# Flamingo layer: moving the third part of the early keys to VectorE, reordering one ScalarE copy, and moving TensorE's wait for the last queries

### What does this kernel compute?

```python
# x (32, 112, 256), ctx (32, 375, 128); 16 heads of 16; 8 experts of 1024, capacity 896 tokens
h = layernorm(x)
q = h @ Wq + bq;  k = ctx @ Wk + bk;  v = ctx @ Wv + bv
attn = softmax(q_h @ k_h.T / 4)              # per batch and head, 112 x 375
x = x + tanh(g_xattn) * ((attn @ v_h) @ Wo + bo)
S = sigmoid(layernorm(x) @ Wg).T;  G, I = top_k(S, 896)      # per expert
out = (gelu(xn[I] @ W1 + b1) @ W2 + b2) * G
x = x + tanh(g_ffn) * scatter_add(out, I)
```

### What does the change do?

The steps `j` = 1 to 4 make the third part of their keys in another way. Before, TensorE subtracted the second part from the bank (`keys(kb, 0, 2)`, `keys(kb, 1, 2)`) and ScalarE rounded what was left at the start of the next step. Now VectorE makes it with `k_third`, within the same step, behind `q_low(j, 0)` and `q_low(j, 1)`. ScalarE makes the second part of half `t = 1` ahead of the copy of the transposed context instead of behind it. TensorE's wait for the last parts of the queries moves from ahead of the loop over `m` to item `u = 3` of its first step, ahead of the first product into `pM[0]`.

```diff
@@ scalar, in each early step j
-                if 2 <= j <= EARLY_K + 1:
-                    for t in range(2):
-                        k_part(j - 2, t, 2)
                 q_piece(j, 0, 0)
...
                 q_piece(j, 1, 1)
+                if kb is not None:
+                    k_part(kb, 1, 1)
                 if j < 4:
                     ct_copy(j)
-                if kb is not None:
-                    k_part(kb, 1, 1)
@@ vector, in each early step j
                 maxima(5, 6)
                 q_low(j, 0)
+                if 1 <= j <= EARLY_K:
+                    k_third(j - 1, 0)
                 maxima(6, 8)
                 if j == 6:
                     max_parts(0)
                 q_low(j, 1)
+                if 1 <= j <= EARLY_K:
+                    k_third(j - 1, 1)
@@ tensor, keys(b, t, part)
                 else:
                     pe.matmul(bank[:, 0:LK], negb[:], kp[b % 2][:, part - 1, t, 0:LK], start=False, stop=True,
-                              skip_group_check=True).then_inc(k_ready[t], 1 if b < EARLY_K else 2)
+                              skip_group_check=True).then_inc(k_ready[t], 2)
@@ tensor, in each early step j
                 q_rest(j, 2, 0)
                 if kb is not None:
-                    keys(kb, 0, 2)
                     keys(kb, 1, 1)
...
                 q_rest(j, 2, 1)
-                if kb is not None:
-                    keys(kb, 1, 2)
-            for t in range(2):
-                pe.wait_ge(q_cut[t], 3 * G)
             for m in range(FIRST, LAST):
...
                     if u == 3:
                         maxima_of(m + 2, 13)
+                    if u == 3 and m == FIRST:
+                        for t in range(2):
+                            pe.wait_ge(q_cut[t], 3 * G)
                     if u == 3 and live(m + 2):
                         bank_free(m, A_PIECES, 3)
                         values(m + 2, 0)
```

### What did one profiled run look like?

How to read it: one execution, slowest core, us unless ns; L and a number is a source line. 1 busy time by engine, 2 the same in 40 slices (tenths; PEclk the granted TensorE clock), 3 DMA queues, 4 the chain that set the end, 5 groups by cost and what they waited for, 6 DMA issues and landing times. The chain is left out here.

```text
span 920.7 us, 22337 instructions
## 1 busy us (share of the span) xinstructions
PE 840.8 (91%) x8400; PEld 673.9 (73%) x8400; DVE 697.1 (76%) x1892; ACT 579.9 (63%) x1259; POOL 236.1 (26%) x212
## 2 busy tenths in 40 slices
PE   5898999999999999999999304999999999999995
PEld 3555778778777777777777203888888989888885
DVE  7787898898888888889886685887686767664542
ACT  2766776776776776776766112849484766747471
POOL 5750000000000000000000242076464656644404
PEclk9999999999999999999999555999999999999998
DMA  7735675575675576575531301353516253543203
GB/s 192 186 87 115 138 172 141 144 172 139 146 171 139 146 174 146 136 176 147 118 81 33 114 0 39 106 147 72 132 47 137 51 131 58 137 114 82 35 6 41
DMA packets 96212, 104.64 MB, mean 114 GB/s; under 512 B 11745, under 2 KB 92273, under 8 KB 96113
## 3 DMA queue, kind: packets, MB, share of 16 engines
q1 hardware_dynamic: 84128, 88.50, 38.3%
q0 software_dynamic: 10752, 14.69, 9.1%
q10 hardware_dynamic: 1232, 0.12, 0.1%
HBM read 39.60 MB, written 14.68 MB: 59 GB/s over the span
## 5 line engine op out<-in xcount | busy, mean ns | idle before, releaser
L432 DVE TENSOR_REDUCE a_nm<-a_pS 112x1 f32<-112x375 f32 x512 | 265.2, 541 | 50.4 <-PE a_pS L689 46.9
L287 ACT ACTIVATE a_P<-a_pT 128x448 f32<-128x448 f32 x258 | 139.4, 548 | 62.4 <-PE a_pT L683 61.3
L689 PE MATMUL a_pS<-a_kst,a_qst 96*112 96x375 bf16 x512 | 154.1, 331 | 4.3 <-DVE a_nm L432 1.9
L1641 PE MATMUL e_p<-w2hl,e_hh 128*128 128x512 f32 x440 | 156.9, 397 | 0.0
L683 PEld LDWEIGHTS a_pT<-a_qst,a_kst 98*128 98x128 bf16 x1536 | 109.9, 98 | 41.2 <-issue 10.9
L683 PE MATMUL a_pT<-a_qst,a_kst 98*128 98x112 bf16 x1536 | 133.1, 212 | 2.2 <-ACT a_P L287 1.3
L1643 PE MATMUL e_p<-w2hl,e_hl 128*128 128x256 f32 x440 | 122.9, 279 | 0.0
L1147 POOL MEMSET r_factors<- 128x1 f32 x12 | 0.5, 103 | 457.4 <-POOLq L62 457.2
L1435 POOL DMA_INDIRECT out_dram<-e_y,e_idx x56 | 89.4, 1596 | 110.6 <-ACT e_y L1474 104.6
L1521 DVE TENSOR_TENSOR e_hl<-e_hid,e_hh 128x384 fp32r<-128x384 f32 (+1 forms) x128 | 77.8, 623 | 48.9 <-ACT e_hh L1467 41.3
L1641 PEld LDWEIGHTS e_p<-w2hl,e_hh 128*128 128x128 f32 x440 | 82.5, 187 | 18.6
(11 more groups left out here) (236 smaller groups left out, 1553.9 us busy)
## 6 DMA issues: line engine op xcount, KB each, us to landing
a_kst<-a_kp SPq DMA_DIRECT2D x192, 192.0 KB, 3.5
w<-in_L_ffn_W_dram SPq DMA_DIRECT2D x16, 1024.0 KB
a_qst<-a_qp SPq DMA_DIRECT2D x96, 112.0 KB, 3.6
a_craw<-in_ctx_dram SPq DMA_DIRECT2D x32, 128.0 KB
a_room<-in_x_dram SPq DMA_DIRECT2D x8, 448.0 KB, 5.8
a_xb<-in_x_dram SPq DMA_DIRECT2D x32, 112.0 KB, 2.9
out_dram<-a_x SPq DMA_DIRECT2D x32, 112.0 KB, 1.9
xn_scratch<-a_x SPq DMA_DIRECT2D x32, 112.0 KB, 2.1
```

What stands on the lines that cost most here:

```text
L287: act.activation(P[(4 * b + quad) % 3][:, c, :], pT[u % 2][:, 0:4 * LQ], ACT.Exp).then_inc(exp_done, 1)
L432: dve.tensor_reduce(nm[:, h:h + 1], pS[h % 2][0:LQ, 0:LK], AXX, ALU.max, negate=True).then_inc(s_used, 1)
L689: pe.matmul(pS[h % 2][0:LQ, 0:LK], q_of(b, slice(0, ROWS), h), kst[b % 4][0:ROWS, h, 0:LK], start=True, stop=True).then_inc(s_ready, 1)
L1641: pe.matmul(p2[g % 2][:], hh[:, f, rows], T.w2hl[r % 2][:, f].rearrange("p q d -> p (q d)"), start=(f == 0), stop=(f == 7), skip_group_che ...
```

### How fast was the old version?

| | value |
|---|---|
| time, median of 3 runs | 921.13 us (920.87 to 923.66) |
| profiled execution, its own time | 922.48 us |
| span of its profile | 920.7 us |
| mean granted TensorE clock | 0.963 of full |
| TensorE busy, 15 to 29, 29 to 43, 43 to 57 us (14 us each) | 13.11, 12.71, 12.22 us |
| VectorE busy, the same | 11.66, 9.41, 11.31 us |
| ScalarE busy, the same | 8.87, 10.45, 8.94 us |
| first product of steps 2, 3, 4, 5 starts at | 27.79, 35.65, 43.50, 51.64 us |
| TensorE busy, 71 to 90 us | 16.27 of 19 us |
| TensorE busy, 200 to 440 us | 240.00 of 240 us |

### Did it help?

The kernel needs nearly the same time, 0.30% less.

| | before | changed kernel |
|---|---|---|
| median of 20 runs each, taken together | 922.63 us (920.82 to 926.34) | 920.73 us (917.89 to 922.97) |
| ratio, changed to before | | 0.9970, 95% interval 0.9958 to 0.9982 |
| span of the profiled execution | 920.7 us | 920.0 us |

The changed kernel is 0.3% faster: 922.63 x 0.0030 = 2.8 us by the ratio, 1.9 us by the medians. The two profiled executions differ by only 0.7 us, so the trace must be read by stretches.

A forecast was written before the change was run, and what follows sets the result against it. TensorE's order was taken to pace the early steps, with a loop through ScalarE and VectorE, and TensorE to bound the loop behind. 921.1 - 0.4 (early steps) - 1.1 (loop start) = 919.6 us, range 917.6 to 921.8.

The forecast's parts named there:

- the two places of the gain: Early steps, net 0.4 us, and the start of the loop over `m`, about 1.1 us.
- the early steps: Steps before the loop: about 1.1 us gained in three, step 5 about 0.7 us later, net 0.4 us.
- the start of the loop: TensorE's 1.58 us wait for VectorE's last query part: about 1.1 us of it stays gained.
- the wait and the subtraction: End of steps 1 to 3: 0.81 us wait and 0.33 us subtraction go; by TensorE alone 1.1 us per step.
- a loop over VectorE: Early steps: copies, query parts and third parts end 8.9 us behind step start; loop closes in about 7.4 us, against 7.85.
- the discount on top of it: Early steps: VectorE's idle 1.40 us nearly used up, statistics later, so only 0.3 to 0.45 us per step counted.
- Step 5's start: Step 5 waits for all early keys cut, about 0.7 us later relative to step 4's start.
- The wait ahead of the loop: TensorE works during the 1.58 us; about 1.1 us kept, the rest lost to row maxima and exponentials.
- The way to the other side: VectorE sets early steps, steps 2 to 5 grow about 0.6 us each: 922.0 us; slower by over 0.3%: 0.07.
- the bound of slower: Whole kernel: slower by over 0.3%, given 0.07; 922.0 us was called hardly beyond it.
- a gain beyond 0.3%: Whole kernel: needs the full 1.1 us of three steps and the full 1.58 us; chance 0.22.
- The chance of 0.71: Whole kernel: chance given to a time within 0.3% of before.

### Why was the prediction right, and where it was not?

The prediction was 919.6 us from a median of 921.13, that is 1.5 us less, with a range of 917.6 to 921.8 us. Measured were 920.73 us against 922.63 in the same series, a ratio of 0.9970 (0.9958 to 0.9982). The direction, the range and the two places of the gain were right. The sum came close in part by luck: it took 0.4 us from the early steps, where about 1.3 were measured, and 1.1 us from the start of the loop, where 0.78 were measured. These are 2.1 us at full clock, and the two errors partly cancel.

**The main cause** of the gain is two waits of TensorE that went away. First, at the end of each of the early steps 1 to 3 TensorE stood 0.81 us for a part of the keys that ScalarE made behind a copy. With ScalarE's order alone changed, those steps took 7.26, 7.16 and 7.16 us, where they took 8.03, 7.86 and 7.85, and the stretch from the start of step 1 to the first output copy took 68.35 us, where it took 70.13. Second, the wait for the last queries ahead of the loop: with it alone moved, the first exponential came 0.77 us earlier. With both and without the third parts on VectorE the stretch took 67.42 us, 2.7 us less, and the kernel measured 0.9965 of before (0.9948 to 0.9983). The loop behind keeps it: from the first exponential to the first output copy every kernel took 13.61 or 13.62 us, and from there to the last output copy the kernel before took 417.08 us (89.89 to 506.97) and the kernel with both parts 417.08 too (87.55 to 504.63). So attention lasts to about 507 us in these traces, and not to about 460 as the description of the kernel before has it. Each of the two parts by itself is too small for the timed runs: 0.9982 (0.9959 to 1.0004) for the order, 0.9983 (0.9966 to 1.0001) for the late wait. There the traces decide.

**Which part of the change does it.** The prediction took the wait and the subtraction (0.33 us) away together and priced the third parts on VectorE; it never asked what the reordered copy does alone. The runs show that it does the whole of it: the 0.48 us of the copy and the 0.22 us of waiting ahead of it are the 0.70 us by which a step shortens. Taking the subtraction away as well brought nothing on top: with it kept, steps 2 and 3 took 7.16 us, and with it gone 7.25. The third parts on VectorE take the same wait away by another road (steps of 7.25 us with them alone). Beside the order they add nothing and cost: 69.59 us less 1.54 us for the fallen clock is 68.05 us for the changed kernel, against 67.42 without them, 0.6 us. The runs' times don't resolve this (0.9970 against 0.9965, with intervals that overlap); the traces do.

**The early steps' loop.** The prediction closed a loop over VectorE at 7.4 us and then counted only 0.3 to 0.45 us per step, 1.1 us in three. The loop itself was right: VectorE's last third part ended 8.8 us behind its step's start (8.9 forecast), the next step's keys product started 0.11 us behind it (43.40 us, the third part ending at 43.29) and 1.7 us into that step, and the steps took 7.25 us. The term was mis-sized by the discount on top of it: steps 1 to 3 took 21.50 us in the changed kernel, where they took 23.74, 2.2 us less. Some 0.2 us of step 1 vary between traces of the same code (8.03 us before, 7.85 with only the later wait moved).

**Step 5's start.** The prediction put it 0.7 us later against the start of step 4; it came 0.9 us later (9.04 us, where it was 8.14). TensorE waits there for all early keys, and VectorE makes its last third part behind two query parts. This is the price of the third parts.

**The wait ahead of the loop.** The prediction kept 1.1 of 1.58 us; 0.78 us were kept in the changed kernel. It named the cause of the loss (row maxima): TensorE then stood 0.49 us for a score bank, and two products that had taken 0.50 us took 0.82, as the second waited again.

**The way to the other side, and the bounds.** The prediction's other way was that steps 2 to 5 each grow by about 0.6 us as VectorE's statistics come late. Steps 2 and 3 shortened by 0.6 us, step 4 grew by 0.9, and step 5 at full clock took 8.45 us, where it took 8.42. Two of its bounds were wrong by its own numbers. It called 922.0 us hardly beyond the bound of slower, but 0.3% above 921.13 is 923.9 us. It said that a gain beyond 0.3% needs the full 1.1 us of three steps and the full 1.58 us; these give 3.3 + 1.58 - 0.7 = 4.2 us, and 0.3% is 2.8 us. The chance of 0.71 for a time within 0.3% can't be judged by this result: the interval of 0.9958 to 0.9982 lies on both sides of that bound, and the 2.1 us of the traces (70.13 less 68.05) are 0.23%.

**The clock.** The prediction didn't foresee it. In the changed kernel's trace TensorE was busy for 0.68 of the 2 us from 48 to 50 us, stood 1.67 us until 50.76, and then ran at 1.2 GHz for about 3 us; four matmuls took 3.32 us instead of 1.74, and the step 1.5 us more. With the third parts alone the same happened, 1.7 us; with the order and the third parts changed and the wait for the last queries left ahead of the loop, TensorE stood 1.65 us at this place, and the clock stayed up. None of the four traces whose wait there was 0.82 us shows a fall. The Trainium skill, page "TensorE: Matmul & The Clock Gate", section "What's actually happening", says that "the default state is throttled, and activity releases the throttle"; by that rule a longer idle time can bring the low clock back, and these traces agree, with the addition that nearly the same wait brought it in two traces of three. How many of the timed runs hold such a fall isn't shown. Their spread doesn't tell: it is 5.1 us in the changed kernel (917.89 to 922.97) and 5.5 us in the kernel before (920.82 to 926.34).

### What carries over to other kernels?

When a change has several parts, ask of each whether it alone takes the wait away that you count. Here one instruction per early step, moved ahead of a copy in ScalarE's order, did what eight instructions moved to VectorE also did, and without a new wait for VectorE at the next place where all parts must be ready. Look at what stands ahead of the releasing instruction on its own engine, its idle time included. And when two profiles of a small change disagree with their timed runs, compare stretches and granted clocks before spans.

### What did the runs show of the hardware that was not expected?

- A wait of TensorE of 1.65 to 1.68 us at the start of step 5 was followed by 1.2 GHz for about 3 us in two of three traces (cost 1.5 and 1.7 us), one of 0.82 us in none of four. With matmuls filling the wait the clock stayed at 2.4 GHz.
- The clock also fell at 501 us in the changed kernel's trace (0.72 over 500 to 506 us, 1.00 before). From the first output copy (89.81 us) to the last (508.11 us) it took 418.30 us, where the kernel before took 417.08: 1.2 us. In the 3 us from 498 to 501 TensorE had been busy for 2.28 us, and in the kernel before, where the clock stayed up, for 2.29. No other trace shows a fall at that place, and what set it off stays open.
- Step 5 took 8.76 to 8.78 us in the two kernels with the order changed and no third parts on VectorE, 8.42 to 8.45 us in the others at full clock (leaving aside the one with matmuls put into the wait, 8.34). The traces show where the 0.3 us lie: TensorE stood 0.67 or 0.68 us for row maxima in the middle of the step, where it stood 0.32 to 0.35 us in the others, as VectorE came to them late. VectorE had been held up in normalising one batch of tokens while GpSimd filled a part of `kst`. The rows of both in step 5, with the order and the late wait changed (the step starts at 49.73 us) and in the kernel before (51.64 us):

```profile
50.20 2.65 POOL L615 MEMSET a_kst<- 2x3072 int32 x1
...
51.02 1.99 DVE L421 TENSOR_SCALAR a_room<-a_room,a_xmv,a_xrs 112x256 f32<-112x256 f32 x1
```

```profile
51.22 2.65 POOL L615 MEMSET a_kst<- 2x3072 int32 x1
...
52.93 1.10 DVE L421 TENSOR_SCALAR a_room<-a_room,a_xmv,a_xrs 112x256 f32<-112x256 f32 x1
```

VectorE's instruction ended 0.15 to 0.17 us behind GpSimd's in step 5 of all eight traces, whether it took 1.10 or 2.02 us, and took 0.41 us in step 2 of the kernel before, where GpSimd was idle. With the order changed and no third parts on VectorE the fill ended 3.1 us behind the start of step 5, in the other kernels 2.2 to 2.8 us behind it (again at full clock and without matmuls in the wait). That VectorE waits for the fill to end is read from these times; no experiment moved the fill.
